# Audio tower on one core: FFN centering folded into weights, full-width variances, fewer matmuls for sums and ranks, zeroing per copy, a replayed order

## The edit

- The mean of the FFN's 512 values is no longer taken from them: the centering goes into fc2's weights once, at the start (center_ffn, finish_ffn), and the variance is the mean of squares less the square of the mean (msq, vs). n0_b goes into the biases of fc1 and fc2.
- Four of the five variances of a group are formed by one 128x128 matmul over 504 columns, whose result is on all partitions; the logarithm and the exponential then work on 128x504, and the spread goes.
- The keys' sum is a 129th column of the outer product; the ranks take five matmuls in place of fourteen.
- Zeroing is counted per copy; the fills of copies 1 and 2 are issued further apart.
- The step lengths with which the order is played are others. LARGE goes from 1e30 to 1e18.

```diff
-B1_PE = ["var0", "spread0", "fc1_0", "fc1_1", "fc1_2", "fc1_3", "mean", "var1", "spread1", "fc2"]
...
+B1_PE = ["var0", "fc1_0", "fc1_1", "fc1_2", "fc1_3", "var1", "spread1", "fc2"]
...
-        ("center2", "PE", .9, "b1.r2 h1s-1"), ("sq2", "ACT", 1.2, "center2"), ("var2", "PE", 1.0, "sq2"),
-        ("rs2", "ACT", .5, "var2"), ("spread2", "PE", .6, "rs2"), ("h1", "DVE", 1.45, "spread2 a2.hb store-1"),
-        ("center3", "PE", .9, "h1"), ("sq3", "ACT", 1.2, "center3"), ("var3", "PE", 1.0, "sq3"), ("rs3", "ACT", .5, "var3"),
...
+        ("center2", "PE", .95, "b1.r2 h1s-1"), ("sq2", "ACT", .95, "center2"), ("var2", "PE", .95, "sq2"),
+        ("rs2", "ACT", 1.15, "var2"), ("h1", "DVE", 1.36, "rs2 a2.hb store-1"),
+        ("center3", "PE", .95, "h1"), ("sq3", "ACT", .95, "center3"), ("var3", "PE", .95, "sq3"), ("rs3", "ACT", 1.15, "var3"),
...
-UNIT_WORK = [("load", "SP", .1), ("T", "PE", .75), ("xT", "ACT", .62), ("G", "PE", 1.15), ("ge", "ACT", .4), ("gm", "DVE", .33),
-             ("L", "ACT", 1.0), ("h", "DVE", .9), ("H", "PE", .75), ("hT", "ACT", .62), ("Y", "PE", 1.05), ("yo", "ACT", .62),
+UNIT_WORK = [("load", "SP", .1), ("T", "PE", .53), ("xT", "ACT", .48), ("G", "PE", 1), ("ge", "ACT", .28), ("gm", "DVE", .24),
+             ("L", "ACT", .84), ("h", "DVE", .8), ("H", "PE", .53), ("hT", "ACT", .48), ("Y", "PE", 1), ("yo", "ACT", .48),
              ("put", "SP", .1)]
-HOP, LANDING, TRANSFER = .2, 3.0, 1.45
+HOP, LANDING, TRANSFER = .17, 3.8, 1.46
 AHEAD = ("seg", "comb", "unit", "b2", "b1", "a2", "a1")
...
+        FILLS = 16 * len(fills) // COPIES
+        fill_at = {}
+        for n in range(len(fills)):
+            fill_at[3 * n + 2 if n < len(fills) // COPIES else 12 * n - 9 * (len(fills) // COPIES) + 2] = n
...
-                if k == 0:
-                    sp.wait_ge(zeroed, 16 * len(fills))
+                if s < COPIES and k == UNIT0[s]:
+                    sp.wait_ge(zeroed[s], FILLS)
...
-            def variance(dst, sq, n):
+            def variance(dst, sq):
+                return mm(dst[:, 0:N], jmat[:, :], sq, start=True, stop=True)
+
+            def means(dst, sums):
                 for s in range(GS):
-                    last = mm(dst[0:T, s:s + 1], sq[:, s * T:(s + 1) * T], nth[:, n:n + 1], start=s == 0,
-                              stop=s == GS - 1, skip_group_check=True)
+                    last = mm(dst[:, s:s + 1], sums[:, s * T:(s + 1) * T], nth[:, 1:2], start=True, stop=True)
                 return last
...
-                    variance(FA[1], a_sq, 0).then_inc(a2_pe, 1)
-                if step == "spread":
-                    pe.wait_ge(a2_act, did(A2_ACT, "rs", a))
-                    spread(FA[1], a_small[:, 1, 0:GS]).then_inc(a2_pe, 1)
+                    variance(FA[1], a_sq[:, 0:N]).then_inc(a2_pe, 1)
...
-                        mm(FA[0][:, s * D:(s + 1) * D], kv[:, s, 0:D], kv[:, s, D:2 * D], start=True, stop=True)
-                    for s in range(GS):
-                        last = mm(FA[1][:, s:s + 1], kv[:, s, 0:D], ones[0:T, 0:1], start=True, stop=True)
+                        last = mm(FA[s // 2][:, (s % 2) * (D + 1):(s % 2 + 1) * (D + 1)], kv[:, s, 0:D], kv[:, s, D:2 * D + 1],
+                                  start=True, stop=True)
...
-                    variance(FB, sqa[:, 0, :], 0).then_inc(b1_pe, 1)
-                if step == "spread0":
-                    pe.wait_ge(b1_act, did(B1_ACT, "rs0", b))
-                    spread(FB, b1_small[:, 1, :]).then_inc(b1_pe, 1)
+                    variance(FB, sqa[:, 0, :]).then_inc(b1_pe, 1)
...
-                if step == "mean":
-                    pe.wait_ge(b1_dve, did(B1_DVE, "hs1", b))
-                    mm(FB[:, 0:N], jmat[:, :], sqa[:, 2, :], start=True, stop=True).then_inc(b1_pe, 1)
                 if step == "var1":
                     pe.wait_ge(b1_dve, did(B1_DVE, "ssum", b))
-                    variance(FB, sqa[:, 0, :], 1).then_inc(b1_pe, 1)
+                    means(FB[0:T, 0:GS], sqa[:, 0, :])
+                    means(FB[0:T, GS:2 * GS], hsum).then_inc(b1_pe, 1)
...
-                    first = True
-                    for s in range(GS + 1):
-                        for earlier in range(s):
-                            last = mm(FX[0:T, s * E:(s + 1) * E], all1[:, :], mask[:, earlier, :], start=first, stop=False,
-                                      skip_group_check=True)
-                            first = False
-                        if s < GS:
-                            last = mm(FX[0:T, s * E:(s + 1) * E], before[:, :], mask[:, s, :], start=first, stop=False,
-                                      skip_group_check=True)
-                            first = False
+                    mm(FX[0:T, 0:GS * E], before[:, :], mask[:, :, :], start=True, stop=False, skip_group_check=True)
+                    for s in range(GS):
+                        last = mm(by_seq(FX[0:T, (s + 1) * E:(GS + 1) * E], E), all1[:, :],
+                                  mask[:, s:s + 1, :].to_broadcast([T, GS - s, E]), start=False, stop=False, skip_group_check=True)
                     last.then_inc(b2_pe, 1)
...
+            def center_ffn():
+
+                pe.wait_ge(setup_dve, MEMSETS + 7)
+                for j in range(FC):
+                    mm(FX[:, 0:D], jmat[:, :], wfc2[:, j, :], start=j == 0, stop=j == FC - 1)
+                for j in range(FC):
+                    last = mm(FX[:, D + j:D + j + 1], wfc1[:, j * D:(j + 1) * D], col["n0_b"], start=True, stop=True)
+                last.then_inc(setup_pe, 1)
...
-            def root(own, done, dst, src, which):
-                go(dst, src, ACT.Ln, bias=eps[0:T, which:which + 1]).then_inc(own, 1)
+            def root(own, done, dst, src, which, scale=1.0):
+                go(dst, src, ACT.Ln, bias=eps[0:dst.shape[0], which:which + 1], scale=scale).then_inc(own, 1)
                 act.wait_ge(own, done)
                 go(dst, dst, ACT.Exp, scale=-0.5).then_inc(own, 1)
...
-                    root(a2_act, did(A2_ACT, "lnv", a), a_small[:, 1, 0:GS], FA[1][0:T, 0:GS], 0)
+                    root(a2_act, did(A2_ACT, "lnv", a), a_sq[:, 0:N], FA[1][:, 0:N], 0, FC)
...
                 if step == "fsq01":
-                    act.wait_ge(b1_dve, did(B1_DVE, "c01", b))
+                    act.wait_ge(b1_act, did(B1_ACT, "gelu", b))
                     go(flat(sqa[:, 0:2]), flat(ff[:, 0:2]), ACT.Square).then_inc(b1_act, 1)
                 if step == "fsq23":
                     act.wait_ge(b1_dve, did(B1_DVE, "s01", b))
-                    go(flat(sqa[:, 0:2]), flat(ff[:, 2:4]), ACT.Square).then_inc(b1_act, 1)
+                    go(flat(sqa[:, 1:3]), flat(ff[:, 2:4]), ACT.Square).then_inc(b1_act, 1)
+                if step == "msq":
+                    act.wait_ge(b1_pe, did(B1_PE, "var1", b))
+                    go(b1_small[:, 0, :], FB[0:T, GS:2 * GS], ACT.Square).then_inc(b1_act, 1)
                 if step == "rs1":
-                    act.wait_ge(b1_pe, did(B1_PE, "var1", b))
-                    root(b1_act, did(B1_ACT, "ln1", b), b1_small[:, 3, :], FB[0:T, 0:GS], 1)
+                    act.wait_ge(b1_dve, did(B1_DVE, "v1", b))
+                    root(b1_act, did(B1_ACT, "ln1", b), b1_small[:, 3, :], b1_small[:, 2, :], 1)
...
+                if n in fill_at:
+                    i, lo, hi = fills[fill_at[n]]
                     if n == 2:
                         act.wait_ge(setup_pool, 1)
                     act.dma_start(xs[i].rearrange("(p r) d -> p (r d)", p=128)[:, lo:hi], flat(yg)[:, 0:hi - lo])\
-                        .then_inc(zeroed, 16)
+                        .then_inc(zeroed[i], 16)
...
-                if b == 0 and i == 0:
-                    pool.wait_ge(zeroed, 16 * len(fills))
+                if s < COPIES and b == FIRST[s] and i == 0:
+                    pool.wait_ge(zeroed[s], FILLS)
...
+                if b == 0 and i == 0:
+                    for copy in zeroed:
+                        pool.wait_ge(copy, FILLS)
...
-                    tt(bdv[:, :, :], FA[0][:, :].rearrange("p (s c) -> p s c", c=D),
-                       bdm[:, :].unsqueeze(1).to_broadcast([D, GS, D]), mul).then_inc(a2_dve, 1)
-                    tt(bds[:, :].rearrange("p (s h) -> p s h", h=HEADS), FA[1][:, 0:GS].unsqueeze(2).to_broadcast([D, GS, HEADS]),
-                       hm[:, :].unsqueeze(1).to_broadcast([D, GS, HEADS]), mul).then_inc(a2_dve, 1)
+                    for i in (0, 1):
+                        outer = by_seq(FA[i][:, 0:2 * (D + 1)], D + 1)
+                        tt(bdv[:, 2 * i:2 * i + 2, :], outer[:, :, 0:D], bdm[:, :].unsqueeze(1).to_broadcast([D, 2, D]), mul)\
+                            .then_inc(a2_dve, 1)
+                    for i in (0, 1):
+                        outer = by_seq(FA[i][:, 0:2 * (D + 1)], D + 1)
+                        tt(by_seq(bds[:, 2 * i * HEADS:(2 * i + 2) * HEADS], HEADS), outer[:, :, D:D + 1].to_broadcast([D, 2, HEADS]),
```

(147 more changed lines are left out.)

8 lines of the change are left out of this document (3 added, 5 removed).

## The program it belongs to

```python
h = cumlogsumexp_gru(x)          # zf, zi, zh = x @ W + b; a log-space scan over 126 steps
def block(src):
    qk = einsum(q, k) + dm       # 8 heads of 16; dm is a fixed decay
    o = (qk / maximum(abs(qk.sum(-1)), 1)) @ v; o = norm_per_head(o)
    x = ln(src + (silu(g) * o) @ wo.T + bo, n0_g, n0_b, 1e-5)
    y = gelu(x @ fc1.T + fc1_b)  # 512 wide, exact gelu
    y = ln(y, ln_ffn_g, ln_ffn_b, 1e-6) @ fc2.T + fc2_b
    return ln(x + y, n1_g, n1_b, 1e-5)
h = h + block(layernorm(h))
def moe(x):
    # top 6 of softmax(x @ router.T + bias); a token's slot in its expert is its rank there
    # expert_out = (silu(x @ w_gate) * (x @ w_up)) @ w_down, weighted, plus two shared experts
out = h + moe(layernorm(h))
```

## Where the time went without the edit

| | |
|---|---|
| time, median of 3 runs | 3061.63 us (3052.09 to 3062.08) |
| profiled execution, its own time | 3058.88 us |
| its span | 3057.1 us |
| busy: PE, DVE, ACT, GpSimd | 2445.8 us (80%), 2045.1 (67%), 1851.3 (61%), 1711.8 (56%) |
| mean granted clock of TensorE | 0.83 |
| 306 to 459 us: PE, DVE, ACT, GpSimd busy, of 153 us | 115.2, 107.3, 73.7, 66.4, at granted clock 0.69 |
| 2601 to 2754 us: the same | 136.6, 100.9, 99.8, 119.5, at 0.89 |
| rows of group 0 made by VectorE, rows of group 5 | at 186.6 us, at 502.8 us |
| first scatter of GpSimd | at 222.8 us, after a wait of 220.0 us for the zeroing DMAs |
| the 14 rank matmuls of a group, all 32 groups | 31.1 + 24.2 us busy on PE |
| a short step of ScalarE in a root (126x4) | 0.205 us |
| GpSimd: scatters, gathers (768 each) | 825.8 us and 883.8 us busy |

### One profiled run, no edit

One profiled execution on the slowest core, in us unless ns is written; L12 is line 12 of the kernel. 1 busy time (PEld: TensorE's weight loads), 2 busy tenths in 40 slices (PEclk: granted clock), 3 DMA queues, 4 the chain that ended last, 5 costly groups with the idle time before them and its releaser, 6 DMA issues.

```text
span 3057.1 us, 44662 instructions
## 1 busy us (share of the span) xinstructions
PE 2445.8 (80%) x13479; PEld 1826.5 (60%) x13479; DVE 2045.1 (67%) x5507; ACT 1851.3 (61%) x3425; POOL 1711.8 (56%) x1541
## 2 busy tenths in 40 slices
PE   2786778999986898986689998778999888988770
PEld 1454545676754676764467776446777676766660
DVE  2576766767767668668778676778866667666442
ACT  2555544778764567774457786446877676666550
POOL 0006435322257777437777333777742777777757
PEclk6777766899986799997789998678999788988785
DMA  8551111333321344431125332113433243444440
GB/s 225 230 223 51 34 33 37 91 108 108 100 76 49 89 137 134 125 90 53 47 75 150 108 107 68 40 40 102 141 113 102 84 123 115 121 113 130 139 123 24
DMA packets 425814, 310.28 MB, mean 101 GB/s; under 512 B 55178, under 2 KB 404090, under 8 KB 421108
## 3 DMA queue, kind: packets, MB, share of 16 engines
q1 hardware_dynamic: 343012, 193.78, 21.3%
q0 software_dynamic: 73728, 65.37, 8.4%
q10 hardware_dynamic: 8848, 48.30, 4.3%
HBM read 154.46 MB, written 186.65 MB: 112 GB/s over the span
## 4 chain that ended last, share of the span: by engine, by line
PE 45%; DVE 22%; POOL 15%; issue 8%; ACT 8%; ACTq 1%; DMA 1%; POOLq 0%; DVEq 0%
POOL yg L1033 11%; PE MX L777 6%; PE GU L763 5%; POOL xs L1019 4%; PE FB L681 4%; PE FB L668 2%; PE FA L634 2%; PE MX L770 2%; PE MX L747 2%; PE MX L592 2%; PE FX L556 2%; PE FB L560 2%; PE FX L560 2%; DVE yg L1384 1%; PE FA L624 1%
## 5 line engine op out<-in xcount | busy, mean ns | idle before, releaser
L1019 POOL DMA_INDIRECT xs<-xtok,rows x768 | 825.8, 1075 | 1052.4 <-DVE mf L1326 239.3
L1033 POOL DMA_INDIRECT yg<-ys,rows x768 | 883.8, 1151 | 284.6 <-issue 254.4
L777 PE MATMUL MX<-wdn,hT 64*128 x2432 | 372.5, 297 | 60.6 <-ACT hT L981 54.8
L777 PEld LDWEIGHTS MX<-wdn,hT 64*128 64x128 f32 x2432 | 315.5, 199 | 137.6 <-issue 131.9
L763 PE MATMUL GU<-wgu,xT 128*128 x2432 | 373.9, 301 | 24.6 <-ACT xT L966 20.9
L763 PEld LDWEIGHTS GU<-wgu,xT 128*128 128x128 f32 x2432 | 326.7, 207 | 80.5 <-issue 68.6
L987 ACT ACTIVATE yo<-MX 128x512 f32<-128x512 f32 x304 | 180.8, 595 | 153.6 <-PE MX L777 150.0
L770 PE MATMUL MX<-eye,p_t 128*64 128x128 f32 x1216 | 201.9, 293 | 59.3 <-DVE p_t L1375 58.5
L981 ACT ACTIVATE hT<-MX 64x512 f32<-64x512 f32 x304 | 178.0, 586 | 77.8 <-PE MX L770 73.5
L1373 DVE TENSOR_TENSOR p_t<-GU,s_t 128x256 f32<-128x256 f32 x304 | 127.5, 420 | 136.5 <-ACT s_t L976 135.7
L747 PE MATMUL MX<-eye,xa 128*128 128x128 f32 x1216 | 203.8, 295 | 10.3 <-ACT yo L987 3.4
(11 more groups left out here) (250 smaller groups left out, 5129.4 us busy)
## 6 DMA issues: line engine op xcount, KB each, us to landing
xa<-xs SPq DMA_DIRECT2D x304, 256.0 KB
ys<-yo SPq DMA_DIRECT2D x304, 256.0 KB, 2.5
xs<-yg ACTq DMA_DIRECT2D x33, 1152.0 KB, 4.2
xs<-xtok,rows POOLq DMA_INDIRECT x768
yg<-ys,rows POOLq DMA_INDIRECT x768
hs<-h SPq DMA_DIRECT2D x32, 252.0 KB
hr<-hs SPq DMA_DIRECT2D x32, 252.0 KB
out<-hr SPq DMA_DIRECT2D x32, 252.0 KB, 2.1
```

What stands on the lines that cost most here:

```text
L777: last = mm(M[:, t], hT[:, t], wdn[:, bass.ds(e, 128)], start=True, stop=True)
L1019: pool.indirect_dma_start(xs[s % COPIES][0:ROWS[s], :], bass.IndirectOffsetOnAxis(ap=rows[:, b % HELD, i:i + 1].bitcast(u32), axis=0), xto ...
L1033: pool.indirect_dma_start(yg[0:T, n % YB, j * D:(j + 1) * D], None, ys[s % COPIES][0:ROWS[s], :], bass.IndirectOffsetOnAxis(ap=rows[:, b % ...
```

## Measured

Run time went down by 2.5%.

| | before | after |
|---|---|---|
| median time | 3056.86 us (3042.03 to 3062.08) | 2975.28 us (2966.80 to 2983.14) |
| ratio | 1 | 0.9746, 95% interval 0.9715 to 0.9778 |
| span of the profiled execution | 3057.1 us | 2977.5 us |
| busy: PE, DVE, ACT, GpSimd | 2445.8, 2045.1, 1851.3, 1711.8 us | 2280.2, 1975.1, 1937.2, 1704.1 us |
| mean granted clock of TensorE | 0.83 | 0.847 |

The kernel became 2.5% faster, about 82 us.

The account below looks back on a forecast made before the run. It took no engine as saturated throughout, with PE holding 45% of the chain of waits; PE -96, DVE -23 and ACT +16 summed to -103 us, giving 2955 us, range 2870 to 3025.

Parts of the forecast that it names:

- The busy times: Busy time over 32 groups: PE -170 us of 2446, DVE about -70, ACT about +120 from full-width logarithm and exponential.
- the one from busy time to span: Busy savings scaled by each engine's share of the chain of waits: PE -96, DVE -23, ACT +16, sum -103 us.
- The order was priced at zero: The new order in which engines take their steps was given zero effect, with a wide margin.
- strongest way to the other side: Replayed order, ACT steps three times longer, fits expert units worse, starves GpSimd before gathers: about 3095 us; slower 0.07.
- Zeroing per copy was given nothing: First scatter moves from 222.8 to at best 186.6 us, but GpSimd then waits for later groups' rows: no gain.
- GpSimd kept part of the gain from reaching the end: GpSimd, near its rate in the last 450 us, withholds part of the gain; clock or better packing may offset it.

## Afterwards

### Why the prediction was right in its number and wrong about the cause

**The main cause of the 82 us is an order that was played again and fits the new work; neither the removed work nor the new step lengths gives it alone.** With the whole change but the old step lengths the kernel took 3036.6 us, ratio 0.9942: in that order the work was worth 18 us. The new lengths, on that work, gave 61 us more. Put alone into the kernel before, they cost 81 us (3132.0 us). A second pair was measured with the order held exactly. With the change's work but for the FFN centering, the order of the kernel before took 3024.1 us and its own order 2951.7 us, so 28 us for the work and 72 us for the order. The granted clock of TensorE was the same on both sides of the 61 us (0.846 and 0.847).

**The busy times were forecast well but for ScalarE's.** The forecast was PE -170, DVE -70, ACT +120 us. The profile has PE 2445.8 to 2280.2 (-165.6), DVE 2045.1 to 1975.1 (-70.0), ACT 1851.3 to 1937.2 (+85.9, a third less; why is open). That PE came so near has some luck in it: the profiled execution of the kernel before had a granted clock of 0.83, and with the zeroing alone changed, the same matmuls in the same order took 2425.7 us at 0.846.

**The step that failed is the one from busy time to span.** The forecast scaled each saving by the engine's share of the chain of waits (PE 45%, so 170 us became 96 us), and summed to -103 us. In the two orders played with the old lengths, work of this kind was worth 18 and 28 us. Every engine takes its steps in a fixed order and serves four stages, the units and the sums at once, so most of the freed time of a step became a wait: in the order of the kernel before, with the zeroing per copy in both, the removed work but for the FFN's took 109 us of TensorE's busy time (2425.7 to 2317.0) and only 23 us of the span (3045.6 to 3022.6), and TensorE stood idle for 86 us more. A share of the chain says what ended last, not what the span would lose. Nor is it steady: with one length of the order nudged, the kernel before took the same time (3051.3 us) and its chain had PE at 38% and GpSimd at 25%, in place of 45% and 15%.

The Trainium skill, Perfetto Trace Analysis, section Identifying the Most-Contended Engine, says to optimize the engine with the highest occupancy first, and to judge TensorE's headroom by its rate of arithmetic or the busy share of its weight loads. Here the matmuls had 80% and the weight loads 60%, VectorE 67%; with the old lengths the change took 6.0% of the matmuls' busy time, 11% of the weight loads' and 3.1% of VectorE's, and that gave 0.6% of the time. In this kernel the measurement decides against going by any of these shares alone.

**The order was priced at zero, and that was an error of nearly the same size.** The work was priced 75 to 85 us too high (-103 against -28 and -18); the new lengths were worth -61 to -72 us on this work and hid that. The forecast named, as its strongest way to the other side, a replayed order that lines up worse and leaves GpSimd late, and blamed ScalarE's longer steps for it. Such an order was measured without those longer steps, with the new lengths on the old work. There the last unit ended 22 us later than before, and GpSimd then had 87 gathers left in place of 48. Why the same lengths help the new work and harm the old one stays open. Part of the 61 us may be a draw: changing only the 0.17 us of a handover to 0.20 us cost the kernel after 18 us, and the reverse left the kernel before where it was (3051.3 us). Two such draws don't settle how wide the draw is. But four orders with the new lengths, on this work or nearly all of it, took 2952 to 2993 us, and two with the old ones 3024 and 3037 us.

**The value of single parts stays open, but none is large.** A norm's trade of TensorE time for wide ScalarE steps: with the narrow variances put back the kernel took 2960.4 us, 15 us less than after. The FFN centering put back: 2951.7 us, 24 us less. Both are about as large as the nudge, so neither part is shown to be harmful; what is shown is that neither carries the gain.

**Zeroing per copy was given nothing, and gave nothing.** Alone, in the old order, it had the ratio 0.9993 (0.9962 to 1.0024). The first scatter came 30 us earlier, and GpSimd then waited for the rows of later groups.

**GpSimd kept part of the gain from reaching the end, as forecast: 56 of 135 us.** The last group's rows came 202 us earlier (2787.8 to 2586.0 us), the last unit 135 us (2976.1 to 2840.9), the last gather 80 us (3048.2 to 2968.7). Before, GpSimd had caught up: it idled for 22.1 us and did only the last segment's 48 gathers behind the last unit, from 2979.8 us on. After, the units were ahead of it: it did not pause there, and 89 gathers were left, 128 us of work. Leaving out half of the late gathers brought the end to 2911.8 us with the units where they were (2834.7 against 2840.9 us), which shows that the tail of the kernel after was GpSimd's.

**The number was luck in part.** Two large errors, work too dear and order at zero, had opposite signs, and -103 us came near the measured -82 us.

### What to carry to other kernels

Where a fixed list schedule drives in-order engines, measure a change of work with the old order held, and the order by itself, before crediting either: here 18 to 28 us were work in the old orders and 61 to 72 us order on the new work. Do not carry an order's lengths to another work unmeasured: the same lengths cost the old work 81 us. Run a nudged order or two, so that you know how large a difference may be a draw (18 us here), and do not read the value of a part from less than that. Look at what an engine still has to do when the one that feeds it is done. If it paused and then does only the last portion (48 gathers), the feeder sets the end; if it has a backlog (89 gathers), what the feeder wins further is lost, and the backlog is the next thing to cut.

### What the runs showed of the hardware that was not expected

- An indirect transfer of 126 rows keeps GpSimd 1.07 us busy (a gather) or 0.99 us (a scatter) in the median, and 0.30 us of idle put down to "issue" lies between two that follow each other. The 89 gathers at the end of the kernel after took 128 us, 1.44 us each, with GpSimd busy for 101 us of it. So in a stretch in which it never waited for another engine its busy share was 79%, and the 57% over the span hides that it can be the engine that sets the end.
- The wide logarithm and exponential of a root (672 and 623 ns on 504 columns) are 2.6 and 3 times the narrow ones (about 260 and 205 ns on 4 columns, though 126 times fewer); putting the narrow ones back, with their spreads, took the kernel from 2975.3 to 2960.4 us.
- The same 11663 matmuls took 2317.0 us of TensorE's busy time in one order and 2257.3 us in another, at granted clocks of 0.854 and 0.857.
